# Token norm folded into a centred weight, roots on VectorE, value bias as a matmul row and low part of x1 on GpSimd

### Which function is being tuned?

```python
xn = _layernorm(x)
x  = x + _L0_attn_ref(xn, ...) + (xn @ (W + up_aux @ lora_up @ lora_down @ down_aux).T + b)
#        ^ three rounds of latent attention with norms over the 16 dims of a head:
#          (x - m) * rsqrt(v + eps) * w
xn = _layernorm(x)
# second attention: q, k, v = xn @ q_w + q_b, xn @ kv_w + kv_b; ALiBi, causal softmax, o_w
# second ffn: xr = mu_r*x + (1-mu_r)*x_prev, xk likewise, of the normed x
#             sigmoid(xr @ W_r.T) * (relu(xk @ W_k.T)**2 @ W_v.T)
x  = x + _L1_attn_ref(xn, ...) + _L1_ffn_ref(xn, ...)
```

### What was edited?

- The first token norm is no longer applied to x. W0 (after the low-rank sum) has its mean over the input dimension taken away (wsum: ones x W0 on TensorE; wcen: one VectorE operation), the raw x is transposed and multiplied, and the result is scaled by the token's 1/sqrt(var + eps) as it is added to x, with one fused operation for each 128 tokens.
- The second token norm moves from ScalarE (scale and bias) to VectorE (subtract the mean, multiply by the root); the negated means and their product with the root go.
- The value bias becomes a first matmul of each 128 tokens (`which` x `vrow`, two one-rows that pick the bias's high and low part), and ScalarE copies v out of PSUM with two operations where VectorE added the bias with four.
- The low part of x1 (x1l) moves from VectorE to GpSimd in all eight steps (`SWITCH = 8`).
- The two roots of the latent norms that GpSimd took now go to VectorE, as the other four did.
- Costs, ranks and offsets of the scheduler are new, so the order of all projection work is recomputed. `kact` and `gate` share one buffer that also stages two weights.

```diff
+MIX1 = "DVE"
+SWITCH = 8
+WLO_POOL = ()
+COST = {"turn0": 500, "turn1": 500, "f0": 1460, "q": 1430, "k": 1430, "v": 1430, "kk": 1430, "r": 1430, "kv": 1460}
...
-        if n == 1 and it > 0:
-            op("DVE", 226, r, ("eps", n, it), ("var", n, it))
-            op("POOL", 3600 if w == W else 770, r, ("root", n, it), ("eps", n, it))
-        else:
-            op("DVE", 226, r, ("eps", n, it), ("var", n, it))
-            op("DVE", 226 * 10, r, ("root", n, it), ("eps", n, it))
...
+        op("DVE", 2250, r, ("root", n, it), ("eps", n, it))
...
-        op("ACT", 600, r(0), ("xn", m_), ("dev0", m_), *L(("turn0", m_ - 1)))
...
-        op("ACT", 600, r(7), ("x1n", m_), ("dev1", m_), *L(("turn1", m_ - 1)))
...
+        op("DVE", 460, r(7), ("x1n", m_), ("dev1", m_), *L(("turn1", m_ - 1)))
...
+        op("POOL" if m_ < SWITCH else "DVE", 1230 if m_ < SWITCH else 600, r(10), ("x1l", m_), ("x1h", m_), ("x1T", m_), *L(("v", m_ - 1), ("k", m_ - 1), ("q", m_ - 1)))
...
+        op("ACT" if m_ < SWITCH else "DVE", 560 if m_ < SWITCH else 790, r(18), ("vb", m_), ("v", m_), ("v_ones",), *L(("vst", m_ - 2)))
...
-            def by_token(bk, src_, weight):
+            def by_token(bk, src_, weight, bias_=None):
                 for t in range(TPM):
+                    if bias_ is not None:
+                        pe.matmul(bk[:, t * D:(t + 1) * D], which[:, 0:P], bias_, start=True, stop=False)
                     for n, (k, y, z) in enumerate(TERMS):
                         mm = pe.matmul(bk[:, t * D:(t + 1) * D], src_[y][:, k, t * P:(t + 1) * P], weight[z][:, k, :],
-                                       start=(n == 0), stop=(n == len(TERMS) - 1))
+                                       start=(n == 0 and bias_ is None), stop=(n == len(TERMS) - 1))
                 return mm
 
             def by_dim(bk, src_, weight, size=MS):
...
+                elif kind == "wsum":
+                    after(pe, seen, ("lora", 5), ("consts",))
+                    for k in range(DC):
+                        mm = pe.matmul(high[3][:, 0:D], ones[:, :], wt[:, k, :], start=(k == 0), stop=(k == DC - 1))
...
-                    after(pe, seen, ("xn", m))
-                    mm = turn(bk, lambda t, k: xn[:, t, k * P:(k + 1) * P])
+                    pe.wait_ge(s_x[m % 2], 16 * (m // 2 + 1))
+                    pe.wait_ge(s_in, n_in)
+                    mm = turn(bk, lambda t, k: x[:, m % 2, t, k * P:(k + 1) * P])
...
-                    mm = by_token(bk, x1s, w["wv"])
+                        after(pe, seen, ("brows",), *[("wlo", i) for i in range(len(PRODUCTS))])
+                    mm = by_token(bk, x1s, w["wv"], vrow[:, :] if m < SWITCH else None)
...
-                elif kind == "xn":
-                    after(act, seen, ("dev0", m))
-                    if m > 0:
-                        after(act, seen, ("turn0", m - 1))
-                    for t in range(TPM):
-                        i = A(xn[:, t, :], x[:, m % 2, t, :], ACT.Identity, bias=nb[:, 0, t:t + 1], scale=rstd[:, 0, t:t + 1])
...
-                elif kind == "x1n":
-                    after(act, seen, ("dev1", m))
-                    if m > 0:
-                        after(act, seen, ("turn1", m - 1))
-                    for t in range(TPM):
-                        i = A(x1n[:, t, :], x1[:, m % 2, t, :], ACT.Identity, bias=nb[:, 1, t:t + 1], scale=rstd[:, 1, t:t + 1])
...
+                elif kind == "vb":
+                    after(act, seen, ("v", m), ("v_ones",))
+                    if m > 1:
+                        act.wait_ge(s_v_out[m % 2], 16 * (m // 2))
+                    for t in range(TPM):
+                        i = nc.scalar.copy(v[:, m % 2, :, t, :, 0:HD],
+                                           bank_of["v", m][:, t * D:(t + 1) * D].rearrange("p (g h d) -> p g h d", g=NG, h=GH))
...
-                V.tensor_scalar(nm[:, z, :], mv[:, z, :, 0], -1.0, None, ALU.mult)
...
+                elif kind == "wcen":
+                    after(dve, seen, ("wsum",))
+                    i = V.scalar_tensor_tensor(wt[:, :, :], high[3][:, 0:D].rearrange("p (o n) -> p o n", o=1).to_broadcast([P, DC, D]),
+                                               -1.0 / D, wt[:, :, :], ALU.mult, ALU.add)
+                elif kind == "brows":
+                    dve.wait_ge(s_wl, n_wl)
+                    quarter = P // 4
+                    link(V.memset(pickf, 0.0))
+                    for n in range(2):
+                        V.memset(pickf[quarter * n:quarter * n + 1, :], 1.0)
+                    link(V.tensor_copy(vrow[:, :], vbias[:, :]))
+                    V.tensor_tensor(vrow[quarter:HALF, :], vbias[quarter:HALF, :], vrow[quarter:HALF, :].bitcast(FP32), ALU.subtract)
+                    i = V.tensor_copy(which[:, :], pickf)
...
-                    i = V.tensor_tensor(x1[:, m % 2, :, :], rows(bank_of["f0", m]), x[:, m % 2, :, :], ALU.add)
+                    after(dve, seen, ("dev0", m))
+                    if m < 2:
+                        after(dve, seen, *[("wlo", i) for i in range(1, len(PRODUCTS))])
+                    for t in range(TPM):
+                        i = V.scalar_tensor_tensor(x1[:, m % 2, t, :], bank_of["f0", m][:, t * D:(t + 1) * D], rstd[:, 0, t:t + 1],
+                                                   x[:, m % 2, t, :], ALU.mult, ALU.add)
+                elif kind == "x1n":
+                    after(dve, seen, ("dev1", m), ("x1", m))
+                    if m > 0:
+                        after(dve, seen, ("turn1", m - 1))
+                    for t in range(TPM):
+                        i = V.tensor_scalar(x1n[:, t, :], x1[:, m % 2, t, :], mv[:, 1, t, 0:1], rstd[:, 1, t:t + 1],
+                                            ALU.subtract, ALU.mult)
...
-                        after(pool, seen, ("xn" if z == 0 else "x1n", m - 1))
-                    link(pool.tensor_tensor(rstd[:, z, :], ve[:, z, :], neghalf[:, 0, 0:TPM], ALU.pow))
-                    i = pool.tensor_tensor(nb[:, z, :], nm[:, z, :], rstd[:, z, :], ALU.mult)
+                        after(pool, seen, ("x1" if z == 0 else "x1n", m - 1))
+                    i = pool.tensor_tensor(rstd[:, z, :], ve[:, z, :], neghalf[:, 0, 0:TPM], ALU.pow)
...
+                elif kind == "x1l":
+                    after(pool, seen, ("x1h", m), ("x1T", m))
+                    if m > 0:
+                        after(pool, seen, *[(n, m - 1) for n in "qkv"])
+                    i = pool.tensor_tensor(x1s[1][:, :, :], x1T[:, m % 2, :, 1:MS + 1], x1s[0][:, :, :].bitcast(FP32), ALU.subtract)
```

More of the change, by code:

```diff
@@ L151, in width @@
     return W if it + 1 < ROUNDS else OWN * DC * E0
+MIX1 = "DVE"
+SWITCH = 8
+WLO_POOL = ()
+COST = {"turn0": 500, "turn1": 500, "f0": 1460, "q": 1430, "k": 1430, "v": 1430, "kk": 1430, "r": 1430, "kv": 1460}
 FRONT_HOP = 60
 FRONT_TAIL = {"PE": 178, "ACT": 131, "DVE": 100, "POOL": 70, "SP": 2200}
[L156 to L164, removed]
+HOLD = 0.01
+SKEW = {"dev0": 117, "turn0": -106, "xTl": -608, "f0": -300, "bias": 401, "dev1": -422, "x1h": -888, "x1T": -1185,
+        "brows": -1883, "gap": 187, "wlo": 370, "r": 92, "rests": -706, "ffn": 834, "var": 471, "sqr": -259,
+        "sub1": -544, "hi": -1499, "wsum": -369, "x": -288, "vb": 471, "kv": 180, "again": 69, "fst": -539,
+        "lora": 501, "k": -1097, "q": -991, "whi": -887, "dif": -118, "root": 519, "sub2": -1210, "pick": -289,
+        "sqf": -928, "kk": -441, "cen": -408, "vt": 601, "lat": -1043, "x1st": 883, "lo": 417, "const": 2061,
+        "small": -579, "mix": -698, "vst": 1648, "re": 891, "gate": 796, "keys": 839, "x1l": -890, "ksl": -152,
+        "relu": -1348, "wcen": -1113, "stats1": -530, "sq": -1132, "v": -80, "xn": 1482, "more": -1609, "mrows": -808,
+        "mixl": -537, "stats0": 613, "mst": 418, "latp": -881, "x1": -239, "x1n": -771, "marks": 329, "mixh": 186,
+        "st": -254, "xTh": -37, "turn1": -144, "mid": 44}
 class FrontPlan:
@@ L263, in front_steps @@
     op("DVE", 100, c(0, 3), ("centre", 1), ("centre", 0))
-    op("DVE", 700, 15, ("small",), ("in", "weights"))
+    op("DVE", 500, 15, ("small",), ("in", "weights"))
+    op("DVE", 1000, 16, ("brows",), ("in", "weights"))
     op("PE", 600, c(0, 0), ("rows", "turn"), ("rows", "norm"), ("in", "early"))
     op("DVE", 600, c(0, 2), ("rows", "xT"), ("rows", "turn"))
-    op("PE", 1800, c(0, 1), ("first", 1), ("rows", "xT"))
-    op("PE", 1800, c(0, 3), ("first", 0), ("rows", "xT"))
-    op("PE", 1800, c(0, 5), ("first", 2), ("rows", "xT"), ("centre", 1))
+    op("PE", 2000, c(0, 1), ("first", 1), ("rows", "xT"))
+    op("PE", 2000, c(0, 3), ("first", 0), ("rows", "xT"))
+    op("PE", 2000, c(0, 5), ("first", 2), ("rows", "xT"), ("centre", 1))
     op("ACT", 750, c(0, 1), ("cur", 1, 0), ("first", 1))
@@ L446, in front_steps @@
[L446 to L450, removed]
-        op("SP", 500, r(40), ("fst", m_), ("ffn", m_), tail=4000)
[L452 to L455, removed]
```

(22 more changed lines are left out.)

107 lines of the change are left out of this document (57 added, 50 removed).

### What does the profiler show before the change?

How to read it: one execution, slowest core, us unless ns; L and a number is a source line. 1 busy time by engine, 2 the same in 40 slices (tenths; PEclk the granted TensorE clock), 3 DMA queues, 4 the chain that set the end, 5 groups by cost and what they waited for, 6 DMA issues and landing times.

```text
span 455.9 us, 9572 instructions; the slowest of 8 cores (450.8 to 455.9 us)
## 1 busy us (share of the span) xinstructions
PE 407.6 (89%) x3691; PEld 253.2 (56%) x3691; DVE 348.8 (77%) x646; ACT 268.2 (59%) x574; POOL 199.4 (44%) x304
## 2 busy tenths in 40 slices
PE   9857787799897896989979998999999999999995
PEld 9644675788786896863333433444343443463253
DVE  2586899899898955559978898999989999950212
ACT  1154585668466553740047686877778678858860
POOL 1295369546754712654011332773424221423770
PEclk9895897989898978999969999999999999999999
DMA  7801304142232429954960076252607000015111
GB/s 150 242 6 28 97 2 140 36 129 80 84 119 81 131 30 212 292 172 94 168 156 1 15 143 200 79 92 50 118 21 148 4 1 4 1 49 196 38 47 46
DMA packets 50318, 42.19 MB, mean 93 GB/s; under 512 B 10118, under 2 KB 42880, under 8 KB 50272
## 3 DMA queue, kind: packets, MB, share of 16 engines
q1 hardware_dynamic: 48420, 39.78, 34.7%
q10 hardware_dynamic: 1852, 1.80, 1.9%
HBM read 26.08 MB, written 15.01 MB: 90 GB/s over the span
## 4 chain that ended last, share of the span: by engine, by line
PE 47%; DVE 3%; ACT 2%; issue 1%; DMA 1%; ACTq 1%; POOL 0%; DVEq 0%
PE t_r L2110 15%; PE t_y L2126 14%; PE t_a L2060 9%; PE t_r L2140 3%; PE t_a L2090 3%; DVE t_mxc L2237 2%; ACT t_prob L2173 1%; PE t_a L2066 1%; PE t_r L2135 1%; DMA t_q<-t_mrows 1%; ACTq L2192 1%; DVE t_yT L2261 0%; DVE t_ysw L2250 0%; POOL t_prob L2325 0%; PE t_r L2076 0%
## 5 line engine op out<-in xcount | busy, mean ns | idle before, releaser
L2173 ACT ACTIVATE t_prob<-t_r 128x512 f32<-128x512 f32 (+2 forms) x320 | 152.2, 562 | 55.2 <-PE t_r L2110 54.6
L2237 DVE TENSOR_REDUCE t_mxc<-t_a 128x2 f32<-128x1024 f32 (+3 forms) x152 | 169.6, 1158 | 15.8 <-PE t_a L2066 10.8
L2110 PE MATMUL t_r<-t_q,t_k 122*128 122x128 bf16 (+1 forms) x576 | 90.6, 281 | 4.4 <-ACT t_prob L2173 2.8
L2325 POOL TENSOR_SCALAR_AFFINE_SELECT t_prob<-t_prob 128x512 f32<-128x512 f32 x64 | 40.3, 636 | 88.9 <-ACT t_prob L2173 88.9
L2126 PE MATMUL t_y<-t_prob,t_v 128*32 128x512 f32 (+3 forms) x768 | 77.7, 498 | 0.6 <-POOL t_prob L2325 0.5
L2110 PEld LDWEIGHTS t_r<-t_q,t_k 122*128 122x128 bf16 (+1 forms) x576 | 39.0, 99 | 57.1 <-ACT t_prob L2173 34.4
L2060 PE MATMUL t_a<-t_k,t_q 51*128 51x128 bf16 (+3 forms) x576 | 57.9, 278 | 4.4 <-DVE t_mxc L2237 2.2
L2060 PEld LDWEIGHTS t_a<-t_k,t_q 51*128 51x128 bf16 x576 | 21.3, 94 | 56.1 <-DVE t_mxc L2237 32.0
L2126 PEld LDWEIGHTS t_y<-t_prob,t_v 128*32 128x32 f32 x768 | 17.6, 109 | 21.6 <-issue 13.4
L2250 DVE STREAM_TRANSPOSE t_ysw<-t_y 128x512 f32<-128x512 f32 x16 | 11.3, 709 | 21.2 <-PE t_y L2126 21.2
L1542 POOL TENSOR_TENSOR f_part<-f_rest,f_part 128x512 bf16<-128x512 f32 x16 | 19.4, 1217 | 17.1 <-ACT f_part L1102 17.0
(11 more groups left out here) (277 smaller groups left out, 829.9 us busy)
## 6 DMA issues: line engine op xcount, KB each, us to landing
scr_q<-f_part SPq DMA_DIRECT2D x16, 192.0 KB, 2.5
scr_k<-f_part SPq DMA_DIRECT2D x16, 192.0 KB, 2.7
t_q<-scr_q SPq DMA_DIRECT2D x14, 192.0 KB, 4.9
t_k<-scr_k SPq DMA_DIRECT2D x14, 192.0 KB, 5.5
t_q<-scr_q SPq DMA_DIRECT2D x42, 64.0 KB
t_k<-scr_k SPq DMA_DIRECT2D x42, 64.0 KB
scr_values<-f_v SPq DMA_DIRECT2D x8, 272.0 KB, 3.4
t_v<-scr_values SPq DMA_DIRECT2D x8, 272.0 KB, 5.6
```

The lines of the kernel that those rows point to most:

```text
L2110: mm = pe.matmul(ring[n % RING_BANKS][:, at * w + lo:at * w + hi], k[z][0:depth, head, j * P:(j + 1) * P], q[z][0:depth, head, q0 + lo:q0 ...
L2173: nc.scalar.activation(prob[:, at % SLOTS, h0:h0 + m, 0:w], ring[n % RING_BANKS][:, 0:m * w].rearrange("p (h n) -> p h n", h=m), ACT.Exp). ...
L2237: V.tensor_reduce(out, data, AX.X, ALU.max, negate=True).then_inc(s_au, 1)
L2325: pool.affine_select(piece, piece, [[0, GH], [1, P]], ALU.is_ge, zero, base=0, channel_multiplier=-1).then_inc(s_mask, 1)
```

### What were the times without the change?

| what | value |
|---|---|
| time, median of 2 runs | 461.16 us (459.26 to 463.06) |
| the profiled execution's own time | 457.77 us |
| its span, slowest of 8 cores | 455.9 us (450.8 to 455.9) |
| PE busy in the span | 407.6 us, 89% |
| DVE busy | 348.8 us, 77% |
| ACT busy | 268.2 us, 59% |
| POOL busy | 199.4 us, 44% |
| last operation of the projection steps (the last f_ffn) starts | 201.2 us |
| granted TensorE clock, median of die 0 and die 1 | 0.945, 0.952 |

### What was expected?

VectorE was taken to bound about half of the projection part; relieved by 4 to 8 us, and with shorter waits pulling TensorE's work forward, that part would end 8 us earlier: 461 - 8 = 453 us, range 444 to 462.

### Faster or slower?

Slower: a run takes 1.7% more time than it did.

The changed kernel took 466.56 us, median of 11 runs (464.6 to 473.16), against 459.44 us for the kernel before on the same chip (10 runs). The ratio is 1.0169 with a 95% interval of 1.0122 to 1.0216: slower by about 7 us.

What follows compares the result with a forecast made beforehand.

Steps and rivals of the forecast that it cites:

- The change relieves VectorE by 4 to 8 us: VectorE in the projection part: 19.6 us taken off, 9.7 us, 3.8 us and perhaps 2 us put on.
- The low part of x1: Projection part, VectorE to GpSimd: 8 operations of 683 ns, 5.5 us off VectorE, at roughly twice the price on GpSimd.
- The normalisation of x1: Projection part: 16 operations put on VectorE, at most 474 ns each, less if one tensor operand runs faster.
- The negated mean: Projection part: 16 operations of 322 ns taken off VectorE, 5.2 us.
- The two roots: Latent norms, GpSimd to VectorE: some twenty small operations of 192 ns median, 3.8 us put on VectorE.
- the values of v: Projection part: the value bias taken off VectorE, 32 operations of 278 ns, 8.9 us.
- the new x1: Projection part: 16 scaled additions put on VectorE, sized by a 128x256 operation that took 474 ns.
- twice the price: The low part of x1 costs GpSimd roughly twice what it cost VectorE, on the path to q.
- VectorE bounds half of the front, so its relief moves the end: Projection part: VectorE, busy 28.21 and 28.99 of 30 us from 60 to 120 us, bounds about half.
- An 8 us earlier end: The projection part, ending near 202 us, ends 8 us earlier; the attention part keeps its work: 453 us.
- shorter waits: Projection part: they also pull forward what TensorE lacks, towards the 8 us earlier end; no size of their own.
- The strongest way to the other side: Projection part: limiting TensorE, lagging GpSimd's x1l and longer latent roots give 471 us; slower by over 2%: chance 0.07.

### Why was the prediction wrong?

The forecast was 453 us, and the time came out at 466.56, slower by 1.69% (1.22 to 2.16).

The main cause of the slower time is a wait at the end of the projection part that no step of the prediction looked at. ScalarE splits q into parts in one buffer, from which they are stored. In the changed kernel ScalarE computes nothing for 5.1 to 8.3 us on each of the 8 cores before it can split q of the last step, until the store of q of the step before has landed; in the kernel before seven cores don't wait there and one waits 1.7 us. SyncE issues that store at 191.2 us in the median of the cores, 6.7 us later than before, because loads for the attention part are ahead of it in its list, and ScalarE gets on 5.8 to 7.2 us after its issue, with the DMA engines at 0.94 of the stretch on the slowest core. With memory of its own for that one q, and nothing else changed, the ratio fell from 1.0169 (1.0122 to 1.0216) to 1.0023 (0.997 to 1.0076). That the wait carries most of the loss is shown by this. The share is less sure: the ratio counts five executions, with three more of 465 to 467 us it would be about 1.005, and in the mean over the cores the span fell from 459.9 to between 456.1 and 456.8 us, with 454.7 before. The profiled execution, one of the longer ones, has the last operation of the projection steps 1.9 us earlier than the changed kernel, of 5.3 us lost. Some of the rest is what ScalarE spends on issuing seven loads at that place, 2.3 to 3.9 us. With the store merely moved ahead of the loads the ratio was 1.0116 (1.0064 to 1.0168), not clear of the changed kernel's, as the store then took up to 10.6 us from its issue.

On the slowest core the wait cost clock besides: after 6 us almost without work TensorE was granted 0.50 for 3 us, and the matmuls of the product behind the wait took 2.5 us in place of 1.3.

Why the loads come late is argued, not shown: they need what follows the latent rounds, whose roots start 5 to 13 us later in the median. With all operations of the change in the old order the first two rounds were in time again, so the lateness of these comes with the new order. Giving SyncE's list in the old kernel the late load alone made 0.12% (-0.23 to 0.47), so the list alone does not do it.

**"The change relieves VectorE by 4 to 8 us": failed.** VectorE's operations up to 212 us took 176.3 us instead of 165.9. Four terms were mis-sized and one was not in the sum; they overlap in part.

- The low part of x1 was credited with 5.5 us. With it put back on VectorE, its row was 6.6 us and VectorE's total stayed the same (176.1 against 176.3 us). With it on GpSimd, VectorE's small operations on SBUF were longer by what it gave.
- The normalisation of x1 was put at 474 ns or less. Its shortest took 399 ns, but the mean was 695: beside GpSimd's instructions it lasted up to 1380. 16 of them are 11.1 us, and putting them back on ScalarE took 6.1 us off VectorE, the negated mean included.
- The negated mean was credited with 5.2 us. It gave 1.8. The mean of 322 ns that the credit was worked out from came from a few long operations beside GpSimd's; the median was 169. The long times stayed and fell on the next operation (median 170 ns, mean 312).
- The two roots were put at 3.8 us. Back on GpSimd they took 5.4 us off VectorE.
- The squares of the keys (f_ksq), which the change doesn't touch, rose from 746 to 1000 ns, 2 us over eight steps. It is not the low part of x1 on GpSimd: with that back on VectorE they took 1000 ns still, and with all operations in the old order 782. In the new order four of the eight are long, 1.18 to 1.57 us beside other GpSimd instructions, where one of them was.

What held of the sizes: the values of v, 7.0 us busy, left VectorE, the new x1 took 473 ns against 474 read, and the low part took 1.3 us on GpSimd against the 1.4 that "twice the price" gives. In the Trainium skill, "SBUF — State Buffer", section "SBUF: two separate sides", the port pair that VectorE and GpSimd share is told as a lock that is held for a whole instruction, with the loser fully blocked, for a VectorE operation with two SBUF inputs or in a two-port mode. The trace agrees: a 0.19 us operation with two SBUF inputs lasted 1.08 us and ended 0.05 us after GpSimd's, while the 32 operations that read a matmul's bank stayed within 443 to 485 ns.

**"VectorE bounds half of the front, so its relief moves the end": failed.** This is the step that mattered. With the normalisation of x1 alone moved to VectorE in the old kernel, 7 us more on that engine cost 0.18% (-0.24 to 0.59); with it put back on ScalarE in the changed kernel, 6 us less gave nothing (1.0188 against 1.0169). An engine at 28 of 30 us from 60 to 120 us looks like the bound, but behind it the same kernel has a stretch, 150 to 180 us, where it is busy 18.92, and it seems that the lag is made up there, which no run shows. And in the changed kernel, whatever was gained ahead of the last step ended at the store: the first low-part product of the last r started at 199.5 us in the changed kernel, at 199.5 with the low part of x1 back on VectorE, at 199.8 with the normalisation back on ScalarE and at 200.0 with the roots back on GpSimd (before: 195.3). The q of the last step was even reached 3.4 us earlier than before (186.1 against 189.5 us), and nothing came of it.

**"An 8 us earlier end": failed** with both steps above. It was also more than its terms gave: a relief of 4 to 8 us, in a stretch that is half of the part, and the rest credited to shorter waits for which no row was read. Its premise, that the projection's end follows from the engines' work, leaves out what the last step waits for. The wait for a store was put at nothing by being left out; it measured 5.1 to 8.3 us, ScalarE's own issuing of loads in it included.

**The strongest way to the other side** was given as 471 us, by a TensorE that is already the limit, a slower low part of x1 and slow roots. The direction came true, the mechanism not. The roots back on GpSimd gave 1.014 (1.0058 to 1.0221), no sure gain; the low part back on VectorE gave 1.0236, no gain. Something of it is right in the old order of the work, where the value bias and the low part without the rest cost 2.45%, with 4.8 to 5.9 us of TensorE's waits for GpSimd. The new order of the changed kernel has none of that wait, and with the old order all the operations together cost 3.12%. The small operations of the roots did reach 1.3 us, where that sentence had 1.1.

Open: which of the two parts, value bias or low part, does the harm in the old order; what makes the later latent rounds and the loads late; how much of the loss is left without the wait; and whether memory of its own for that q would also make the kernel before faster.

### What carries over to other kernels?

An engine that is busy 28.2 to 29.0 of 30 us is not yet a bound for the time: put work on it, or take it away, and see whether the end moves, and look at the last step of the part, where every lag and every gain is settled. A single buffer whose store stands behind loads in an in-order list was harmless here as long as the loads were early; once they came later it was the critical wait, and memory of its own for the last use undid most of it. Moving the store ahead in the list did not reliably, since it then took longer to land. Before small or SBUF-only work is moved to VectorE, or work from VectorE to GpSimd, count what runs side by side: the price can be the neighbour's duration, not the operation's. And read the median of a row beside its mean.

### What did the runs show of the hardware?

- A VectorE operation with only SBUF inputs can last as long as the GpSimd instruction beside it: 0.19 us became 1.08 and 0.96 us, and a 399 ns normalisation up to 1380 ns. 32 operations that read a matmul's bank stayed between 443 and 485 ns in the same kernel. An operation on 128x2 with one input of that kind, 0.17 us else, lasted 1.12 us beside GpSimd's.
- Taking away the first of two tiny operations saved 1.8 us of 4.2. Their medians were about 170 ns; the long ones, up to 1.18 us, were always the first of the pair, and after the change the one that was left.
- Moving 6.6 us of work from VectorE to GpSimd left VectorE's busy time where it was (176.1 and 176.3 us), as its other operations on SBUF lasted longer.
- After 6.3 us with 0.32 us of work TensorE was granted 0.50, the lower of its two levels (1.2 GHz), for the next 2.95 us, and its matmuls of 128x256 took 0.41 us in place of 0.28; after a wait of 1.27 us, in the kernel with memory of its own for q, the granted clock stayed at 1.00.
- The landing of a store (192 KB) varied with what was under way: about 6 to 7 us from its issue at 195.9 us with the DMA share at 0.94, and a median of 2.9 us over all transfers of that tensor from 170 to 215 us. With it first in SyncE's list, ScalarE got on 7.2 to 10.6 us after its issue, against 5.8 to 7.2 us. The Trainium skill, "DMA: Bandwidth & Descriptors", section "Issuing engines are not separate DMA queues", says that transfers issued by different engines run on the same 16 DMA engines and interleave; the trace agrees as to the engines: from 185 to 210 us on core 4 the profile books 67.9% of the same 16 engines' time to one queue and 23.7% to a second. How the transfers interleave isn't seen in it.
- Issuing is not free for the engine that does it: with the store's wait gone, ScalarE's seven loads stood 2.3 to 3.9 us in front of its next operation.
